# Four sequences written out instead of a loop, the last without the next one's mixer, and the input of the relative attention made ahead of the barrier

## The chip, the core and the metric

The kernel runs on one core of a Trainium2 chip. The metric is device time in microseconds (us), as the median of several runs on the chip; lower is better. Beside the runs there is one profiled execution, whose trace gives the rows below. Engines: PE is TensorE (PEld its weight loads), DVE is VectorE, ACT is ScalarE, POOL is GpSimd, and SP is SyncE, which issues most of the DMAs (SPq in the rows).

## The reference, cut to what matters

The input is four sequences of 1024 tokens with 64 features. Each goes through five layers, and the sequences do not depend on one another:

```python
h = tok_mixer(x)                   # y = (gamma * (q k^T)) v Wo, then PReLU           (called A)
h = h + rel_attention(ln(ln(h)))   # 4 heads, relative positions, softmax             (B)
h = h + causal_attention(ln(h)) ...# rotary positions, causal softmax                 (C)
h = ... + experts_of_8_top2(...)   # gated SiLU experts, of the same block            (M)
h = h + cosine_attention(ln(h))    # top 64 cosine scores of each row, then softmax   (D)
h = h + gelu_experts_top2(ln(h))   # 8 experts, top 2                                 (E)
```

All is in float32; the products that need it are made of a rounded high part and the rest (names in `_hi` and `_lo`).

## The kernel before, in words

There is one block of setup code and then a loop over the four sequences (`nc.Fori(0, B)`, L840), whose body is one block again. In a block each engine has its own program, written out in order, and the engines meet only at semaphores. At the end of a block come an all-engine barrier, the clearing of semaphores by POOL, and a second barrier. The order of the work is thus the order in which each engine's code is written.

Setup loads and splits weights and computes the mixer A of sequence 0, its PReLU and layer norm. The body then runs B, C, M, D and E of one sequence, and weaves the mixer A of the next sequence into D and E: projections (L372, L378) behind M, the products with gamma (`gate_scores`, L459 on DVE) into the rounds of D's search, the output projection (`mix_out`, L474) and the layer norm (L480 to L505) into the end of E. In the last pass this mixer works on a copy of the last sequence, and nothing reads what it makes.

Four places matter here.

**The start of B.** The body begins with the tables that B needs (`turn_cos`, `turn_sin`, L846 on SP). PE turns the normalised input `xn` (named `sq` in the rows, the same memory) with eight transposes (L1018), fills in with seven matmuls that nobody reads (`keep_busy`, L1032), ACT writes it twice (L1316 to `fm`, L1318 to `ones_stack`), DVE splits it into `b_stack` (L1590, L1593; `v_d` in the rows), and then PE starts to prepare the heads (L1042, L1043). POOL sets the two rows of ones that B's input is padded with (L944).

**The search of D.** In each of four rounds (`COUNTS`) the eight rows of scores are counted against a threshold: `BY_VECTOR = 3` of them by DVE (L1782), five by ACT (L1413). Then DVE multiplies two blocks by gamma for the next sequence (L459), and computes the next threshold from the counts (L1789 and on).

**The start of C's attention.** PE projects, then fills in with `keep_busy(14)`, and waits for the last rotary step of DVE (`C_rope` at 15) before the first scores (L1120).

**The end of E and of the body.** POOL's subtraction (L937) paces the rounds of E. After it come the sum over experts, turned back by PE (L1170), added to `h` by DVE (L1586), and the store of `h` by SP (L924):

```python
power(first_base(), lambda dve: experts_half("E", 1))
step(first_normal())
experts_sum("E").then_inc(sem("result"), 1)
```

In setup, the mixer's sum is copied by ACT, brought to other partitions by a DMA (`bring_mix`, L469), and projected by PE (L474).

Of the kernel before, what the change touches and what calls it, by code (L numbers as in the profile page):

```python
# [30 lines left out]
P = 128  # L31
# [4 lines left out]
E = 8  # L36
# [19 lines left out]
BY_VECTOR = 3  # L56
# [78 lines left out]
def build(nc, t, out):  # L135
    with ExitStack() as ctx:
# [370 lines left out]
        with nc.Block() as block:  # L507
# [8 lines left out]
            def _(pool):  # L516
# [13 lines left out]
                raise_to(len(POWERS) - 1).then_inc(sem("powered"), 1)  # L530

# [17 lines left out]
            def _(sp):  # L549
# [26 lines left out]
                sp.wait_ge(sem("A_mix_copied"), 2)  # L576
                bring_mix(sp)
                sp.wait_ge(sem("mix_loaded"), 16)

            @block.scalar  # L580
            def _(act):
# [25 lines left out]
                keep_mix(act)  # L607

            @block.vector
            def _(dve):  # L610
# [74 lines left out]
                step(first_normal())  # L685

            @block.tensor
            def _(pe):
# [22 lines left out]
                mix_out(pe, range(NC))  # L711

# [14 lines left out]
        class Attend:  # L727
# [49 lines left out]
            def tensor(self, pe, scores, values, fix=None, prepare=None, make_values=None, after_scores=None):  # L777
                for kind, x, j in self.steps:
# [23 lines left out]
                    else:  # L802
                        m, w = self.t_at[(x, j)], self.width(x, j)
                        last = 4 * (x % 2) + 3 if self.causal else NC - 1
                        if m == 0 and self.name == "D":
                            pe.wait_ge(sem("A_mix_copied"), 2)
# [33 lines left out]
        with nc.Fori(0, B) as seq:  # L840
            with nc.Block() as block:  # L841

                @block.sync
                def _(sp):
                    for dst, src in ((turn_cos, "rot_cos"), (turn_sin, "rot_sin")):
                        sp.dma_start(dst[:], t[src]).then_inc(sem("rot_loaded"), 16)  # L846
# [16 lines left out]
                    sp.wait_ge(sem("padded"), 3)  # L863
# [21 lines left out]
                    for dst, src in ((region[:, LO], "m_lo"), (region[:, HI], "m_hi")):  # L885
# [6 lines left out]
                    sp.wait_ge(sem("C_out"), 1)  # L892
                    sp.dma_start(fm2[0:D, :], t["xT"][bass.ds(seq + 1, 1)].rearrange("o d t -> (o d) t"))\
                      .then_inc(sem("x_loaded"), 16)
# [3 lines left out]
                    for s in range(NC):  # L898
                        if s >= 2:
                            sp.wait_ge(sem("A_gated"), s - 1)  # L900
                        load_gate(sp, next_tokens, s)
                    sp.wait_ge(sem("A_gated"), NC)
                    sp.wait_ge(sem("A_products"), NC)
# [7 lines left out]
                    sp.wait_ge(sem("A_mix_copied"), 2)  # L911
                    sp.wait_ge(sem("E_down"), NG + 1)
                    bring_mix(sp)
                    sp.wait_ge(sem("rot_loaded"), 32)
# [4 lines left out]
                    sp.wait_ge(sem("A_gate0"), 64)  # L919
                    sp.wait_ge(sem("A_gate1"), 64)  # L920
                    sp.wait_ge(sem("mix_loaded"), 16)
                    sp.wait_ge(sem("x_loaded"), 16)
                    sp.wait_ge(sem("result"), 1)
                    sp.dma_start(out[bass.ds(seq, 1)].rearrange("o (c p) d -> p (o c) d", p=P), h[:])\  # L924
# [3 lines left out]
                def _(pool):  # L928
# [12 lines left out]
                    for n in range(len(POWERS)):  # L941
                        if n == 0:

                            nc.gpsimd.memset(f(ones_stack[D:D + 2, :]), 1.0).then_inc(sem("padded"), 1)  # L944
                            pool.wait_ge(sem("padded"), 1)
                            nc.gpsimd.memset(f(q1[:, :, T:T + 1]), 0.0).then_inc(sem("padded"), 1)
                            pool.wait_ge(sem("padded"), 2)
                            pool.wait_ge(sem("kept"), 80)
                            nc.gpsimd.memset(f(q1_more[:, :, T:T + 1]), 0.0).then_inc(sem("padded"), 1)
                            pool.wait_ge(sem("padded"), 3)  # L950
                            nc.gpsimd.memset(f(k_content[0:D]), 0.0).then_inc(sem("padded"), 1)
                            pool.wait_ge(sem("padded"), 4)
# [14 lines left out]
                            pool.wait_ge(sem("padded"), 4)  # L967
                            nc.gpsimd.memset(fm2[D:D + 1, :], 1.0).then_inc(sem("padded"), 1)

                            pool.wait_ge(AB.s("scores"), 4 * AB.groups)  # L970
                            pool.wait_ge(sem("padded"), 5)
# [24 lines left out]
                def _(pe):  # L996
# [55 lines left out]
                    def scores_b(n):  # L1052
# [7 lines left out]
                        if n == 0:  # L1060
                            pe.wait_ge(sem("padded"), 4)
# [985 lines left out]
```

## Time and profile before

| what | value |
|---|---|
| median of 3 runs | 2233.47 us (2231.4 to 2236.28) |
| profiled execution | 2233.54 us |
| its span in the trace | 2231.8 us |
| PE busy | 1694.1 us, 76% |
| DVE busy | 1572.4 us, 70% |
| ACT busy | 1184.3 us, 53% |
| POOL busy | 491.6 us, 22% |
| mean granted clock of PE | 0.842 of full speed |

The span goes from the first to the last instruction of the trace, and 1.7 us of the execution lie around it. The shares are means over stages with different limits: no engine is busy all the time, and in each stage another wait ends last.

### The profile page before, as it was taken

The numbers are of one execution on the slowest core, as the hardware profiler recorded it, in microseconds if no ns is written. First come the engines' busy times: TensorE is split into PE (matmuls) and PEld (weight loads), VectorE is DVE, ScalarE is ACT, GpSimd is POOL, SyncE is SP. The second block draws the span as 40 slices with busy tenths as digits, with TensorE's granted clock in tenths as the row PEclk, the third lists the DMA queues.
The fourth block names the chain that finished last, engine by engine and source line by source line (L and its number), as shares of the span: only waits on it lengthen the run. The fifth ranks groups of instructions, "written<-read, shape, count | busy, mean of one in ns | idle before, by whom it ended". The sixth has DMA issues, their size and how long they took to land. (4 is left out here: it accounts for less than half of the span.)

```text
span 2231.8 us, 23080 instructions
## 1 busy us (share of the span) xinstructions
PE 1694.1 (76%) x7720; PEld 1216.4 (55%) x7720; DVE 1572.4 (70%) x2600; ACT 1184.3 (53%) x2057; POOL 491.6 (22%) x355
## 2 busy tenths in 40 slices
PE   4589877964859977974777987797386897888468
PEld 2368655623548755651545865564254785666145
DVE  5379675786568867668557967677746896766865
ACT  3147364474726636446463745456563572744646
POOL 5220001510640000421162000060154100033107
PEclk9779888787978979877887988988787897987778
DMA  7330200020041200003014020001103211000300
GB/s 284 96 93 12 85 1 5 19 108 15 6 110 48 78 15 1 5 21 111 10 45 111 12 88 1 5 19 57 66 5 91 66 47 47 1 5 20 113 10 10
DMA packets 35177, 108.49 MB, mean 49 GB/s; under 512 B 9275, under 2 KB 17789, under 8 KB 31566
## 3 DMA queue, kind: packets, MB, share of 16 engines
q1 hardware_dynamic: 33984, 103.79, 15.0%
q10 hardware_dynamic: 1053, 3.01, 0.4%
q8 instruction: 67, 1.10, 0.2%
q14 instruction: 73, 0.59, 0.1%
HBM read 71.73 MB, written 9.31 MB: 36 GB/s over the span
## 5 line engine op out<-in xcount | busy, mean ns | idle before, releaser
L829 DVE TENSOR_TENSOR probsT<-ring,probsT 128x512 fp32r<-128x512 f32 (+3 forms) x512 | 324.4, 638 | 112.8 <-ACT probsT L823 111.7
L823 ACT ACTIVATE probsT<-ring 128x512 fp32r<-128x512 f32 (+3 forms) x512 | 285.6, 558 | 200.9 <-PE ring L800 198.5
L800 PE MATMUL ring<-columns_sb,probs 128*128 128x128 f32 x1856 | 306.4, 286 | 84.5 <-ACT probs L1430 43.3
L937 POOL TENSOR_TENSOR probsT<-probs,probsT 128x512 fp32r<-128x512 f32 x224 | 291.6, 1302 | 194.3 <-ACT probsT L1282 177.6
L800 PEld LDWEIGHTS ring<-columns_sb,probs 128*128 128x128 f32 x1856 | 227.1, 146 | 172.0 <-DVE probsT L829 50.7
L1295 ACT ACTIVATE probs<-scores,nmax 128x1024 f32<-128x1024 f32 (+7 forms) x256 | 236.7, 925 | 74.5 <-DVE nmax L1511 73.4
L1511 DVE TENSOR_REDUCE nmax<-scores 128x1 f32<-128x1024 f32 (+7 forms) x256 | 252.5, 988 | 16.5 <-PE scores L1123 10.0
L501 POOL TENSOR_TENSOR st<-st,exponents 128x8 f32<-128x8 f32 (+1 forms) x25 | 51.2, 2047 | 851.8 <-DVE st L1505 691.9
L811 PE MATMUL context<-probsT,v_pad 128*128 128x512 f32 x448 | 199.9, 446 | 0.0
L1282 ACT ACTIVATE probsT<-probs 128x512 fp32r<-128x512 f32 x224 | 141.5, 632 | 89.2 <-PE context L1162 52.6
L814 PE MATMUL context<-probsT,v_pad 128*128 128x512 f32 x448 | 170.2, 380 | 0.7 <-DVE probsT L829 0.7
L1911 DVE TENSOR_TENSOR probs<-probs,ring 128x512 f32<-128x512 f32 x128 | 86.9, 686 | 85.9 <-PE ring L1151 56.4
L1012 PE MATMUL scores<-rounded,region 128*128 128x512 f32 x320 | 135.0, 422 | 9.3 <-DVE probs L1732 5.6
L1013 PE MATMUL scores<-rounded,region 128*128 128x512 f32 x320 | 131.7, 411 | 0.0
L1032 PE MATMUL ring<-k,posw_hi 128*128 128x512 f32 x352 | 128.0, 523 | 0.0
L1158 PE MATMUL context<-probsT,region 128*128 128x512 f32 x224 | 103.2, 461 | 26.1 <-POOL probsT L937 24.9
L1413 ACT ACTIVATE unread<-probs,cut 128x1024 f16<-128x1024 f32 x80 | 90.8, 1136 | 41.0 <-DVE cut L1804 24.9
L1120 PE MATMUL scores<-q_late,q 128*128 128x512 f32 (+1 forms) x192 | 75.4, 454 | 45.2 <-ACT probs L1295 23.8
L1032 PEld LDWEIGHTS ring<-k,posw_hi 128*128 128x128 f32 x352 | 89.5, 264 | 22.3
L400 PE MATMUL context<-a_retained,f_tok 128*64 128x512 f32 x128 | 69.6, 676 | 41.8 <-DVE a_retained L459 41.8
L1162 PE MATMUL context<-probsT,region 128*128 128x512 f32 x224 | 93.9, 419 | 0.0
L972 POOL MEMSET q_late<- 64x1024 f32 x4 | 3.8, 949 | 387.4 <-PE ring L1079 387.4
(369 smaller groups left out, 3740.1 us busy)
## 6 DMA issues: line engine op xcount, KB each, us to landing
region<-kept_m_hi SPq DMA_DIRECT2D x4, 2304.0 KB, 11.6
a_gate<-in_gateT SPq DMA_DIRECT2D x16, 512.0 KB, 3.4
halves<-in_gateT SPq DMA_DIRECT2D x16, 512.0 KB, 4.4
region<-kept_e_hi SPq DMA_DIRECT2D x4, 2048.0 KB, 9.3
region<-kept_m_lo SPq DMA_DIRECT2D x4, 1536.0 KB, 6.5
q_late<-q SPq DMA_DIRECT2D x16, 256.0 KB, 4.1
region<-kept_e_lo SPq DMA_DIRECT2D x4, 1024.0 KB, 4.7
region<-region SPq DMA_DIRECT2D x12, 256.0 KB, 4.5
```

The source lines that it names most:

```text
L800: ins = nc.tensor.transpose(R[k % 2][:, chunk(a)], probs[:, x % 2, a, chunk(j)], ident[:])
L811: nc.tensor.matmul(C[x % 2][:, w:HALF], values(x, j), probsT[:, 0, m % SPLIT, w:HALF], start=(x < 2 and j == 0), stop=False, skip_group_ch ...
L814: nc.tensor.matmul(C[x % 2][:, w:HALF], values(x, j), probsT[:, 1, m % SPLIT, w:HALF], start=False, stop=(x >= self.groups - 2 and j == last),
L823: nc.scalar.activation(probsT[:, 0, m % SPLIT, w:HALF], R[k % 2][:, w:HALF], ACT.Copy)\
L829: nc.vector.tensor_tensor(probsT[:, 1, m % SPLIT, w:HALF], R[k % 2][:, w:HALF], f(probsT[:, 0, m % SPLIT, w:HALF]), ALU.subtract).then_inc ...
L937: nc.gpsimd.tensor_tensor(probsT[:, 1, n % SPLIT, :], hidden[:, n % 3, :], f(probsT[:, 0, n % SPLIT, :]), ALU.subtract)\
L1012: mm(bank, hi, x_stack[:, half(j)], start=True, stop=False)
L1013: return mm(bank, lo, x_stack[:, half(j)], start=False, stop=True)
L1032: mm(R[1][:], posw_hi[:, 0, 0:P], k1[:, half(k % 2)], start=True, stop=True)
L1282: return fn(dst, src, ACT.Copy)
L1295: fn(probs[:, g % 2, a, 0:w], att.bank("S", x, 0)[:, 0:w], ACT.Exp, bias=nmax[:, x:x + 1], accum_out=rsum[:, x:x + 1])\
L1511: v.tensor_reduce(nmax[:, n:n + 1], att.bank("S", n, 0)[:, 0:width], X, ALU.max, negate=True)\
```

## The change

1. The loop becomes a Python loop, so that the body is in the program four times (`for seq in range(B)`), and addresses that hung on the loop's register are constants.
2. The last body leaves out the mixer of a next sequence on all engines (`if more:`), and there DVE counts four rows a round and ACT four (`BY_VECTOR = {True: 3, False: 4}`).
3. Turning, rounding and padding of B's input move from the start of the body to the end of the one before (and to the end of setup), ahead of the barrier: `turn_next` into the other score bank `S[1]`, `stack_next_by_scalar`, `stack_next_by_vector` and `pad_next`. The fill is now six matmuls, and setup has none.
4. The tables of B are loaded behind C (and in setup right ahead of `bring_mix`) by `load_turns`, no longer at the start of the body.
5. The fill ahead of C's attention is five parts of four matmuls, one behind each of the rotary steps 10 to 14, where it was one part of 14.

```diff
-BY_VECTOR = 3
+BY_VECTOR = {True: 3, False: 4}
...
+        def turn_next(pe):
+
+            for c in range(NC):
+                ins = nc.tensor.transpose(S[1][0:D, chunk(c)], xn[:, c, :], ident[:])
+            ins.then_inc(sem("x_turned"), 1)
+
+        def stack_next_by_scalar(act, turned):
+
+            act.wait_ge(sem("x_turned"), turned)
+            act.wait_ge(sem("A_out"), 1)
+            for dst in (fm, ones_stack):
+                nc.scalar.activation(dst[0:D, :], S[1][0:D, :], ACT.Identity, bias=affine[:, 1:2], scale=affine[:, 0:1])\
+                    .then_inc(sem("B_fm"), 1)
+
+        def stack_next_by_vector(dve):
+
+            dve.wait_ge(sem("B_fm"), 1)
+            nc.vector.tensor_copy(b_stack[0:D, :], fm[0:D, :]).then_inc(sem("B_fm"), 1)
+            dve.wait_ge(sem("B_fm"), 3)
+            nc.vector.tensor_tensor(b_stack[D:P, :], fm[0:D, :], f(b_stack[0:D, :]), ALU.subtract)\
+                .then_inc(sem("B_fm"), 1)
+
+        def pad_next(pool, powers):
+
+            pool.wait_ge(sem("powered"), powers)
+            pool.wait_ge(sem("A_out"), 1)
+            nc.gpsimd.memset(f(ones_stack[D:D + 2, :]), 1.0).then_inc(sem("padded"), 1)
+
+        def load_turns(sp):
+
+            for dst, src in ((turn_cos, "rot_cos"), (turn_sin, "rot_sin")):
+                sp.dma_start(dst[:], t[src]).then_inc(sem("rot_loaded"), 16)
+
...
                 sp.wait_ge(sem("A_mix_copied"), 2)
+                load_turns(sp)
                 bring_mix(sp)
                 sp.wait_ge(sem("mix_loaded"), 16)
+                sp.wait_ge(sem("rot_loaded"), 32)
...
                 mix_out(pe, range(NC))
+                pe.wait_ge(sem("normalised"), 1)
+                turn_next(pe)
+                pe.wait_ge(sem("B_fm"), 4)
+                pe.wait_ge(sem("padded"), 1)
...
-        with nc.Fori(0, B) as seq:
+        for seq in range(B):
+            AD.woven = more = seq < B - 1
+            by_vector_rows = BY_VECTOR[more]
...
-                    for dst, src in ((turn_cos, "rot_cos"), (turn_sin, "rot_sin")):
-                        sp.dma_start(dst[:], t[src]).then_inc(sem("rot_loaded"), 16)
...
+                    if more:
+                        sp.wait_ge(sem("C_out"), 1)
+                        load_turns(sp)
+                        sp.dma_start(fm2[0:D, :], t["xT"][seq + 1:seq + 2].rearrange("o d t -> (o d) t"))\
+                          .then_inc(sem("x_loaded"), 16)
...
-                    turn(xn, sem("x_turned"))
-                    keep_busy(7)
-                    pe.wait_ge(sem("B_fm"), 4)
-                    pe.wait_ge(sem("padded"), 1)
...
-                    keep_busy(14)
+                    for n in range(10, 15):
+                        pe.wait_ge(sem("C_rope"), n)
+                        keep_busy(4)
                     pe.wait_ge(sem("C_rope"), 15)
...
-                        retain_tokens(pe, next_tokens, "A_gated")
+                        if more:
+                            retain_tokens(pe, next_tokens, "A_gated")
...
                     sum_by_token("E")
+                    if more:
+                        pe.wait_ge(sem("normalised"), 5)
+                        pe.wait_ge(sem("E_activated"), 2 * NG)
+                        turn_next(pe)
+                        keep_busy(6)
+                        pe.wait_ge(sem("B_fm"), 4)
+                        pe.wait_ge(sem("padded"), 7)
...
-                        for s in range(2 * k, 2 * k + 2):
-                            gate_scores(dve, next_tokens, s)
+                        if more:
+                            for s in range(2 * k, 2 * k + 2):
+                                gate_scores(dve, next_tokens, s)
...
+                    if more:
+                        step(v.tensor_scalar(shift, shift, -1.0 / D, None, ALU.mult))
+                        step(centered())
+                        squares_of(xc[:])
+                        power(first_base(), lambda dve: experts_half("E", 1))
+                        first_normal().then_inc(sem("normalised"), 1)
+                    else:
+                        experts_half("E", 1)
                     experts_sum("E").then_inc(sem("result"), 1)
+                    if more:
+                        stack_next_by_vector(dve)
```

Three places show how the order moves. The rows give line, operation, output and input, and shape; the branches are those that each engine takes at the ends of blocks. On TensorE, at the end of the body and the start of the next, before the change (the first three rows end the body, and behind its last branch the program goes on at L995 again):

```order
L1170 MATMUL scores<-columns_sb,halves 128x64 x8
L841 UNCONDITIONAL_BRANCH
L840 COMPARE_AND_BRANCH
...
L1018 MATMUL scores<-columns_sb,sq 64x128 x8
L1032 MATMUL ring<-k,posw_hi 128x512 x7
L1042 MATMUL scores<-ones_stack,posw_lo 128x512
```

And the same place of the change, between the first sequence and the second:

```order
L1216 MATMUL scores<-columns_sb,halves 128x64 x8
L501 MATMUL scores<-columns_sb,sq 64x128 x8
L1080 MATMUL ring<-k,posw_hi 128x512 x6
L885 UNCONDITIONAL_BRANCH
L1043 UNCONDITIONAL_BRANCH
L1086 MATMUL scores<-ones_stack,posw_lo 128x512
```

The transposes and the fill now stand ahead of the end of the block, the conditional branch back is gone, and the first work behind the barrier is the first matmul of B's preparation.

On SyncE, the DMAs at the end of setup, before the change and then with it:

```order
L574 DMA kept_qk_lo<-qk_lo 64x768 x2
L469 DMA fm<-mix_kept 64x1024
L507 UNCONDITIONAL_BRANCH
L840 UNCONDITIONAL_BRANCH
L843 UNCONDITIONAL_BRANCH
L846 DMA turn_cos<-in_rot_cos 128x1024
L846 DMA turn_sin<-in_rot_sin 128x1024
```

```order
L608 DMA kept_qk_lo<-qk_lo 64x768 x2
L529 DMA turn_cos<-in_rot_cos 128x1024
L529 DMA turn_sin<-in_rot_sin 128x1024
L469 DMA fm<-mix_kept 64x1024
L540 UNCONDITIONAL_BRANCH
L887 UNCONDITIONAL_BRANCH
```

The two tables, which came behind the barrier, are now issued ahead of the DMA of the mixer's sum (`fm<-mix_kept`), in the same queue.

On VectorE, one round of D's search in the last sequence (the second of the four), before and then with the change:

```order
L1782 TENSOR_SCALAR unread_70,cut<-probs,cut 128x1024 x3
L459 TENSOR_TENSOR a_retained_56<-scores0,a_gate_57 128x1024
L459 TENSOR_TENSOR a_retained_56<-scores1,halves 128x1024
L1789 TENSOR_SCALAR cut<-cut 128x3
L1791 TENSOR_SCALAR cut<-cut 128x5
L1795 TENSOR_SCALAR cut<-cut 128x8
```

```order
L1829 TENSOR_SCALAR unread_70,cut<-probs,cut 128x1024 x4
L1837 TENSOR_SCALAR cut<-cut 128x4
L1839 TENSOR_SCALAR cut<-cut 128x4
L1843 TENSOR_SCALAR cut<-cut 128x8
L1844 RECIPROCAL cut<-cut 128x8
```

Three counts and two products by gamma become four counts.

## Rows read from the trace of the kernel before

**Rows 1.** The page's head: span and instructions.
```profile
span 2231.8 us, 23080 instructions
```

**Rows 2.** Timeline, third body to fourth: start us, us, engine, line, operation [idle before].
```profile
1691.03 0.69 DVE L505 TENSOR_TENSOR sq<-xc,st 128x512 f32<-128x512 f32 x1 [0.60 <-POOL st L501]
...
1692.69 0.41 SPq L924 DMA_DIRECT2D out<-h  x1
1695.08 0.94 POOL L944 MEMSET ones_stack<- 2x1024 f32 x1 [4.07 <-POOLq L1938]
...
1698.42 1.91 PE L1018 MATMUL scores<-columns_sb,sq 128*64 128x128 f32 x8 [7.25 <-issue]
...
1699.99 3.14 PE L1032 MATMUL ring<-k,posw_hi 128*128 128x512 f32 x7
1700.38 1.20 ACT L1316 ACTIVATE fm<-scores,projections_sb 64x1024 f32<-64x1024 f32 x1 [1.23 <-PE scores L1018]
...
1703.98 0.51 PE L1042 MATMUL scores<-ones_stack,posw_lo 128*128 128x512 f32 x1 [0.85 <-DVE v_d L1593]
```

**Rows 3.** Timeline, end of setup to the first body.
```profile
88.88 0.69 DVE L505 TENSOR_TENSOR sq<-xc,st 128x512 f32<-128x512 f32 x1 [1.77 <-POOL st L501]
...
93.62 1.88 PE L1018 MATMUL scores<-columns_sb,sq 128*64 128x128 f32 x8 [11.33 <-PEq L719]
...
99.14 0.50 PE L1042 MATMUL scores<-ones_stack,posw_lo 128*128 128x512 f32 x1 [0.65 <-DVE v_d L1593]
```

**Rows 4.** Timeline, the mixer's sum brought over in setup.
```profile
75.76 0.48 SPq L469 DMA_DIRECT2D fm<-mix_kept  x1
...
78.61 3.67 PE L474 MATMUL context<-projections_sb,fm 65*128 65x64 f32 x16 [3.30 <-DMA fm<-mix_kept]
```

**Rows 5.** DMA issues of the page: count, KB each, median us to landing.
```profile
a_gate<-in_gateT SPq DMA_DIRECT2D x16, 512.0 KB, 3.4
halves<-in_gateT SPq DMA_DIRECT2D x16, 512.0 KB, 4.4
...
turn_sin<-in_rot_sin SPq DMA_DIRECT2D x4, 512.0 KB, 6.5
```

**Rows 6.** Windows around the fourth start: us, engines' busy time, granted clock (PEclk), DMA.
```profile
1696.00:1700.00 4.00, 1.57 (x9) 1.32 (x9) 0.00 (x0) 1.28 (x1) 0.66 (x4) 0.50 0.96 324
1704.00:1708.00 4.00, 3.59 (x17) 2.73 (x18) 2.75 (x3) 0.27 (x1) 0.00 (x0) 1.00 0.08 18
```

**Rows 7.** Timeline of VectorE, first and last round of the last search.
```profile
2066.32 1.28 DVE L1782 TENSOR_SCALAR_CACHE_REDUCE unread<-probs,cut 128x1024 f16<-128x1024 f32 x1
...
2067.53 1.27 DVE L1782 TENSOR_SCALAR_CACHE_REDUCE unread<-probs,cut 128x1024 f16<-128x1024 f32 x1
...
2072.26 0.16 DVE L1789 TENSOR_SCALAR cut<-cut 128x3 f32<-128x3 f32 x1
...
2089.82 1.28 DVE L1782 TENSOR_SCALAR_CACHE_REDUCE unread<-probs,cut 128x1024 f16<-128x1024 f32 x1
...
2095.70 0.16 DVE L1789 TENSOR_SCALAR cut<-cut 128x3 f32<-128x3 f32 x1
```

**Rows 8.** Timeline, VectorE at the end of the last body.
```profile
2226.94 0.69 DVE L505 TENSOR_TENSOR sq<-xc,st 128x512 f32<-128x512 f32 x1 [0.60 <-POOL st L501]
```

**Rows 9.** Timeline, TensorE ahead of C's attention in the last sequence.
```profile
1878.25 3.44 PE L1032 MATMUL ring<-k,posw_hi 128*128 128x512 f32 x14
...
1886.63 0.48 PE L1120 MATMUL scores<-q_late,q 128*128 128x128 f32 x1 [4.94 <-DVE q_late L1671]
```

**Rows 10.** One line's instructions, third and fourth sequence: ns min/median/max, first and last start.
```profile
L1123 PE MATMUL scores<-future_sb,ident_bf x32: 229/230/330, 1355.2 to 1412.8; 128*128 128x128 bf16 x32
...
L1123 PE MATMUL scores<-future_sb,ident_bf x32: 229/230/330, 1886.9 to 1945.1; 128*128 128x128 bf16 x32
```

**Rows 11.** Windows: first 14 us of C's attention, third and fourth sequence.
```profile
1355.20:1369.20 14.00, 10.02 (x41) 6.38 (x41) 9.54 (x18) 7.97 (x20) 0.00 (x0) 0.65 0.01 2
1886.90:1900.90 14.00, 10.91 (x36) 6.83 (x36) 9.64 (x18) 7.92 (x20) 0.00 (x0) 0.51 0.01 2
```

More of the change, by code:

```diff
@@ L804, in tensor @@
                         last = 4 * (x % 2) + 3 if self.causal else NC - 1
-                        if m == 0 and self.name == "D":
+                        if m == 0 and self.name == "D" and self.woven:
                             pe.wait_ge(sem("A_mix_copied"), 2)
@@ L1211, in _ @@
                     ins.then_inc(sem("D_turned_unit"), 1)
-                    value_tokens(pe)
+                    if more:
+                        value_tokens(pe)
                     pe.wait_ge(sem("D_unit_split"), 2)
@@ L1266, in _ @@
                             down("E", n - SPLIT, NG, e_down)
-                        if n in MIX_OUT_ROUNDS:
+                        if more and n in MIX_OUT_ROUNDS:
                             if n == MIX_OUT_ROUNDS[0]:
@@ L1400, in _ @@
                     copy(d_hi, S[0][:]).then_inc(sem("D_unit_hi"), 1)
-                    copy_values(act)
+                    if more:
+                        copy_values(act)
                     for x in range(NC):
@@ L1408, in _ @@
                         act.wait_ge(sem("D_threshold"), k + 1)
-                        for x in range(BY_VECTOR, NC):
-                            turn = (NC - BY_VECTOR) * k + x - BY_VECTOR
+                        for x in range(by_vector_rows, NC):
+                            turn = (NC - by_vector_rows) * k + x - by_vector_rows
                             if turn >= 3:
@@ L1423, in _ @@
                             fn(apart_far[BY_POOL.index(n)], apart[n], ACT.Relu, scale=-FAR).then_inc(sem("D_apart"), 1)
-                    keep_mix(act)
+                    if more:
+                        keep_mix(act)
                     def sparse_exp(x):
@@ L1462, in _ @@
                     experts_sum("E", NG, [1])
+                    if more:
+                        stack_next_by_scalar(act, 5)
                 @block.vector
@@ L1742, in _ @@
                     step(v.reciprocal(bases[:, 1], bases[:, 0]))
[L1743 removed]
+                    power(v.tensor_tensor(bases[:, 1], bases[:, 1], total, ALU.mult), (lambda dve: split_queries(dve, next_tokens)) if more else None)
                     scaled(f_tok[:], xc[:], roots[:, 0]).then_inc(sem("normalised"), 1)
@@ L1777, in _ @@
                         now, after, of_now, of_before = threshold[k % 2], threshold[(k + 1) % 2], inverse[k % 2], inverse[(k + 1) % 2]
-                        for n in range(BY_VECTOR):
-                            turn = BY_VECTOR * k + n
+                        for n in range(by_vector_rows):
+                            turn = by_vector_rows * k + n
                             if turn >= 3:
```

124 lines of the change are left out of this document (56 added, 68 removed).

## The prediction

> **What bounds the kernel now.** I first read the page's head [rows 1] and the engines' shares: PE, the busiest, works three quarters of the span, so nothing here is worth its busy time, and each edit must be priced at its own place. The profiled execution of 2233.54 us is the span of 2231.8 plus 1.7 around it. It stands 0.07 above the median of the runs shown, 2233.47, so I take the span's sums for the median's without a correction. A measurement of this kernel tells about 0.2%, 4.5 us, from no change: faster is below some 2229.0, slower above some 2237.9.
>
> Next I read the timeline across the boundary between two passes [rows 2]. The reader is to see one chain with no other work beside it: DVE ends `xn` at 1691.03 + 0.69 = 1691.72, and PE starts the heads of B at 1703.98, 12.26 us later. In it lie the barrier (SP ends its last issue at 1693.10, POOL is first behind at 1695.08, so 1.98), then 3.34 in which PE waits for "issue" while POOL and SP have long gone on (1695.08 to 1698.42), then 1.96 from PE's first transpose to ACT's `fm` (1700.38) and 3.60 from there to the first matmul. Then I read the same place at the end of setup [rows 3], where no branch goes back: `xn` ends at 89.57, PE starts at 93.62, the heads at 99.14. The windows [rows 6] give the clock: 0.50 of full speed (1.2 GHz) while PE turns and fills, 1.00 (2.4 GHz) once the heads are under way. Last came the places of the other edits: the bringing of the mix in setup [rows 4], DVE in the last search [rows 7], and PE ahead of C's attention [rows 9 to 11].
>
> **The change part by part.**
>
> *The three boundaries between sequences.* The conditional branch back is gone, and with it, I take it, the 3.34 of PE's "issue". The chain behind `xn` keeps its length, since the same instructions run in the same order: 1.96 + 3.60, and 0.06 for the wake of PE by `xn`'s semaphore, together 5.62. DVE's addition to `h` (0.69) runs beside PE's transposes, and the store of `h` is issued beside ACT's first write, so neither adds. The memset of the padding (0.94) is released with `xn` and ends under the transposes and `fm`; without that cover it would cost at most itself. Behind the chain comes the barrier, 1.98, and 0.1 to the first matmul. That is 7.70 for 12.26: 4.56 less, three times, **-13.7**. Queued behind PE's new wait for `b_stack` is nothing but the end of the block, so no other work is held up. ACT's table load (in the trace it lies beside the transposes) stays beside them or moves under E's sum; DVE's two splits end the block as well.
>
> *The boundary between setup and the first body* has no branch back to lose. It is the same two pieces in the other order: about 5.5 of work (93.62 to 99.14) and 4.05 of barrier (89.57 to 93.62) [rows 3]. There are five more semaphores to clear in setup. No row shows a clear; between nothing and the 2.07 by which the two barriers differ (4.05 against 1.98) I take a small **+0.3**, since most of that difference is there already.
>
> *The tables ahead of the mixer's sum, in setup.* Now PE starts 2.85 after the issue of `bring_mix` (75.76 to 78.61 [rows 4]), and waits for nothing else. With the change two tables of 512 KB stand ahead of it in SP's queue. Pairs of that size land 3.4 (the first) and 4.4 (the second) after their issues [rows 5], and one issue takes 0.41 [rows 2]: so the second lands 4.8 after the start. By the same pair 512 KB take about 4.4 + 0.4 - 3.4 = 1.4, and the sum's 256 KB behind them 0.7: it lands at 5.5, **+2.7** and straight on the path, since all of setup waits for it. Bounds: two issues alone, +0.8, if the transfers share the engines freely; +4.8 if the second table is as slow as `turn_sin` is today (0.4 + 6.5 + 0.7 - 2.85). The row at which I stand, the pair of `in_gateT`, is the nearest in size and on the same queue. In the bodies the tables are loaded behind C with D still to come, so their transfer is covered; uncovered, it would be the 6.5 of the row.
>
> The Trainium skill, DMA: Bandwidth & Descriptors, section Queues, rings and completion order, speaks against this part: on each of the 16 engines descriptors are consumed in the order of the ring, though a later one may complete sooner. By that rule alone the sum would come behind both tables, and the estimate stays at +2.7; were it not so, +0.8. The later landing of the second of a pair agrees [rows 5].
>
> *The clock at the start of B.* Today's fill runs at the low level (seven matmuls in 3.14, 0.45 each [rows 2], against 14 in 3.44, 0.245 each, at the high one [rows 9]), and behind it the heads start at 1.00 [rows 6]. Now PE is idle through the barrier, behind the fill, and behind setup there is no fill at all. So I expect the first of the 12 stages of four matmuls in which the heads are prepared (four heads, three each) at 1.2 GHz: 4 x (0.45 - 0.245) = 0.8, once in each of four sequences, **+3.2**. Bounds: nothing, if the clock survives 2 us of idling, and 2.4 a sequence (three stages), 9.6, if it is slow to come back. I choose one stage, since today the clock is up behind about 3 us of fill, and PE can do as much within the first two stages.
>
> The Trainium skill, TensorE: Matmul & The Clock Gate, section HAM oscillation — how this bites in real kernels, speaks against the change here: between bursts of work an idle gap sets the clock back, and each burst begins cold. PE's 0.50 behind its idle 7.25 us agrees [rows 2, 6]. By the rule the +3.2 stands; without it the term is nothing.
>
> *The fill ahead of C's attention.* PE idles 4.94 between its fill and the first scores [rows 9]. The five parts spread 20 matmuls over that gap, each behind a rotary step that DVE makes anyway; the last part, 4 x 0.245 or 4 x 0.45, has DVE's last step as its cover, and costs up to 0.8 if that step is shorter. What the clock is worth here shows in two sequences of the same code: at 0.65 in the first 14 us [rows 11] 32 instructions of one line take 57.6 from first to last, at 0.51 58.2 [rows 10]. So 0.6 a sequence, **-2.4**; bounds nothing and 2 us a sequence, for 14 us nearer to 1.00 (0.6 for 0.14 of clock, three times that for 0.4 to 0.5): -8.
>
> *The search of D in the last sequence.* From DVE's second count to the first step of the threshold it is 5.94 in the first round and 5.88 in the last [rows 7]. The products by gamma go. There remain three further counts at 1.21 (2066.32 to 2067.53), the last of 1.28, and little more: 3 x 1.21 + 1.28 + 0.1 = 5.0. ACT has one row fewer, so it isn't late. 0.9 in each of four rounds, **-3.6**; the bound is nothing, if a count's result is read back slower.
>
> *The end of the last body.* `xn` no longer stands ahead of the sum over experts [rows 8]: **-0.7**. The rest of the woven mixer in the last body lay beside E, whose rounds POOL paces: nothing, with up to 1 us either way for PE's clock in D and E, which then has less to do.
>
> Sum: -13.7 + 0.3 + 2.7 + 3.2 - 2.4 - 3.6 - 0.7 = -14.2: 2233.5 - 14.2 = **2219.3**.
>
> **The rivals.** *The stall stays.* The blocks still end with unconditional branches, and PE might need its 3.34 behind these too. For it speaks that the trace names no cause but "issue". Against it: at the end of setup PE goes through such branches and is at work 4.05 after `xn`, where the branch back costs it 6.70 (1691.72 to 1698.42) [rows 2, 3]. It would give back 10.0: 2229.3, about at the edge of no change. The Trainium skill, Runtime: NRT & Kernel Launch, section Instruction fetch mechanics, states the rule on which this rests: a taken branch whose target isn't among the pages held waits for the fetch of it. By it the 3.34 would come back wherever the blocks' ends are that far apart in the program, and the time would be that of this rival.
>
> *The fill in C works in full.* Five parts keep PE at 2.4 GHz from the start of C's attention: 2 us a sequence instead of 0.6, 5.6 more: 2213.7. For it speaks a clock of 0.51 to 0.65 there today [rows 11]; against, that the matmuls then wait for DVE and ACT, which are busy 9.6 and 8.0 of the same 14 us.
>
> *Slower: the clock stays down through the heads of B.* If the idle barrier leaves PE at 1.2 GHz for many of the 12 stages, each costs 0.8. Beyond the one counted, 18.6 us bring 2219.3 to 2237.9, 4.65 a sequence: from about seven stages in all on, the change is slower; with all 12 it is 2219.3 + 4 x 11 x 0.8 = 2254.5. Against it: the high level is there within 6 us of the low one today [rows 6].
>
> **How the numbers follow.** The forecast case 0.73, the stall that stays 0.10, the full fill 0.10, the low clock 0.05, others 0.02. The predicted time is that of the forecast case. Its own range: below, clock 3.2, fill 5.6 and tables 1.9, taken together as independent, 6.7; above, clock 6.4, fill 2.4, tables 2.1 and search 3.6, 8.0; and for the moments at which the clock changes in other stages, 0.6 a place as in [rows 10], a few us either way. That is about 2211 to 2228. The range that is to hold 8 in 10 reaches a little to the rivals: 2209 to 2229. Faster by over 0.2%: the forecast case, the full fill, and a share of the stall's, 0.86; within: most of the stall and part of the low clock, 0.09; slower 0.05.
>
> **What would show it.** Behind the barrier PE's first instruction should be a matmul of the heads within 0.5 of POOL's first; a wait of some 3 us for "issue" there means the stall stays. From `xn`'s end to that matmul 7.7. In setup the output projection should start 5 to 6 after the first table's issue. The granted clock in the first 2 us of the heads should be 0.5, and 1.0 soon after. In the last search the first threshold step should come 5.0 after the second count. In C's attention the 32 instructions should span about 57. The prediction would be wrong if the memset, ACT's table load or the tables appear as the last wait of a boundary, or if the interior of a sequence, which I leave alone but for the fill, moves by several us with the clock.

## The result, and the profile after

| kernel | median (us) | ratio to before, 95% interval |
|---|---|---|
| before | 2232.43 (2231.15 to 2236.28, 4 runs) | |
| changed | 2208.82 (2205.83 to 2210.83, 4 runs) | 0.989 (0.9871 to 0.991) |

The change makes the kernel 23.6 us faster. The forecast was 2219.3, and the time lies 0.2 below the lower end of its range. The four runs differ by 5 us among themselves, so it is not the 0.2 that wants a reason, but the 10.5 us between the forecast and the time.

The page's head of the changed kernel, against [rows 1]:

```profile
span 2209.0 us, 22789 instructions
```

The span is 22.8 shorter. The boundary between the third and the fourth body, as a timeline of the changed kernel (columns as in [rows 2]):

```profile
1679.15 0.69 DVE L538 TENSOR_TENSOR sq<-xc,st 128x512 f32<-128x512 f32 x1 [0.61 <-POOL st L534]
1679.17 0.95 POOL L524 MEMSET ones_stack<- 2x1024 f32 x1
...
1679.90 1.92 PE L501 MATMUL scores<-columns_sb,sq 128*64 128x128 f32 x8 [0.61 <-DVE sq L538]
1680.53 0.40 SPq L972 DMA_DIRECT2D out<-h  x1
...
1681.46 2.84 PE L1080 MATMUL ring<-k,posw_hi 128*128 128x512 f32 x6
1681.85 1.20 ACT L509 ACTIVATE fm<-scores,projections_sb 64x1024 f32<-64x1024 f32 x1 [4.03 <-PE scores L501]
...
1684.17 1.22 DVE L517 TENSOR_TENSOR v_d<-fm,v_d 64x1024 fp32r<-64x1024 f32 x1 [0.41 <-ACT ones_stack L509]
...
1687.17 0.48 PE L1086 MATMUL scores<-ones_stack,posw_lo 128*128 128x512 f32 x1 [2.87 <-PEq L1991]
...
1687.42 0.11 POOL L992 MEMSET q<- 128x2 f32 x1 [7.30 <-POOLq L1991]
```

`xn` ends at 1679.84, the heads start at 1687.17: 7.33 in place of 12.26. PE starts 0.25 ahead of POOL here and 0.04 behind it at the other two boundaries, and the wait of its first matmul is put down to the barrier (PEq), no longer to "issue", which is time in which an engine waited for nothing that the profile shows. The barrier takes 1.78 from the end of DVE's last split (1685.39). The memset of the padding ends at 1680.12, and the store of `h` lies beside the turning. The three boundaries became 5.1, 5.4 and 4.9 us shorter.

The end of setup (columns as before):

```profile
73.48 0.35 SPq L529 DMA_DIRECT2D turn_cos<-in_rot_cos  x1
73.87 0.43 SPq L529 DMA_DIRECT2D turn_sin<-in_rot_sin  x1
74.35 0.48 SPq L469 DMA_DIRECT2D fm<-mix_kept  x1
80.30 3.67 PE L474 MATMUL context<-projections_sb,fm 65*128 65x64 f32 x16 [7.27 <-DMA fm<-mix_kept]
90.57 0.69 DVE L538 TENSOR_TENSOR sq<-xc,st 128x512 f32<-128x512 f32 x1 [1.77 <-POOL st L534]
...
101.16 0.76 PE L1086 MATMUL scores<-ones_stack,posw_lo 128*128 128x512 f32 x1 [7.93 <-PEq L761]
```

The output projection starts 6.82 behind the first issue, where it was 2.85 [rows 4]: 4.0 more. From `xn`'s end (91.26) to the heads it is 9.90, before 9.57 [rows 3]: 0.3 more. Setup as a whole grew by 2.0 and not by 4.3, because it came to the first of these issues 2.3 earlier in this profile (73.48 against 75.76), at a place that the change leaves alone.

The first 3.4 us of the heads in the four sequences (windows: stretch, its length, busy time and instructions of PE, PEld, DVE, ACT and POOL, granted clock, DMA share, GB/s):

```profile
101.20:104.60 3.40, 3.40 (x8) 2.49 (x9) 1.23 (x1) 0.00 (x0) 0.56 (x3) 0.50 0.77 154
...
629.10:632.50 3.40, 3.40 (x9) 2.54 (x10) 1.22 (x1) 0.00 (x0) 0.58 (x3) 0.54 0.77 154
...
1155.90:1159.30 3.40, 3.38 (x8) 2.49 (x9) 1.22 (x1) 0.00 (x0) 0.62 (x3) 0.50 0.77 154
...
1687.20:1690.60 3.40, 3.40 (x9) 2.53 (x10) 1.23 (x1) 0.00 (x0) 0.64 (x3) 0.54 0.77 157
```

PE is at 1.2 GHz there, where it was at the high level [rows 6]. The fill ahead of the barrier did raise the clock, but for nothing. Of the next two stretches the first lies in the barrier and the second in the heads:

```profile
1684.30:1687.10 2.80, 0.01 (x1) 0.00 (x0) 1.09 (x1) 0.00 (x0) 0.00 (x0) 1.00 0.00 0
1687.60:1690.80 3.20, 3.20 (x9) 2.35 (x8) 1.35 (x2) 0.00 (x0) 0.51 (x2) 0.50 0.83 169
```

The high level came near the end of the fill, stood while PE had nothing to do, and was gone by the first matmuls of the heads. At the other two boundaries it is the same (1.00 from 626.30 to 629.10 and from 1152.00 to 1154.80).

The first round of the last search on VectorE, and TensorE ahead of C's attention in the last sequence:

```profile
2050.72 1.28 DVE L1829 TENSOR_SCALAR_CACHE_REDUCE unread<-probs,cut 128x1024 f16<-128x1024 f32 x1
...
2055.64 0.17 DVE L1837 TENSOR_SCALAR cut<-cut 128x4 f32<-128x4 f32 x1
```

```profile
1864.29 6.02 PE L1080 MATMUL ring<-k,posw_hi 128*128 128x512 f32 x20 [1.10 <-DVE work L1734]
1871.51 0.33 PE L1164 MATMUL scores<-q_late,q 128*128 128x128 f32 x1 [1.20 <-DVE q_late L1717]
```

From the first count (the prediction calls it the second) to the first step of the threshold it is 4.92, before 5.94 [rows 7]. PE's idle time ahead of the scores is 1.20, before 4.94 [rows 9].

The largest thing that the prediction does not name stands in the middle of D. Behind the search DVE reads a value, and a branch skips a repair that this data does not need and goes on at the products `probs` (L1900; L1852 before). Written out, this branch stands in the program four times, once in each copy of the body. These are the answers on that one line, first of the kernel before and then of the changed one (instructions, then what ended DVE's idle time ahead of them: us in total, times):

```profile
L1852 DVE SCALAR_TENSOR_TENSOR probs<-probs,cut x32: 1275/1277/1285, 518.5 to 2137.1; 128x1024 f32<-128x1024 f32 x32
its engine sat idle before it (us, times) until:
  issue: 13.1, 4
```

```profile
L1900 DVE SCALAR_TENSOR_TENSOR probs<-probs,cut x32: 1274/1278/1285, 516.8 to 2114.9; 128x1024 f32<-128x1024 f32 x32
its engine sat idle before it (us, times) until:
  issue: 6.8, 2
  DVE repeat L1896: 1.9, 2
```

The same instructions wait some 3.3 for "issue" in each of four passes before, and 3.4 in only two of the four copies now; in the other two it is 1.0. As a timeline of VectorE, the first copy and the second:

```profile
516.84 2.48 DVE L1900 SCALAR_TENSOR_TENSOR probs<-probs,cut 128x1024 f32<-128x1024 f32 x2 [3.48 <-issue]
```

```profile
1043.70 2.48 DVE L1900 SCALAR_TENSOR_TENSOR probs<-probs,cut 128x1024 f32<-128x1024 f32 x2 [0.96 <-DVE repeat L1896]
```

I compared the two traces stretch by stretch, from the same instruction to the same instruction:

| stretch | forecast | profile after less before |
|---|---|---|
| three boundaries | -13.7 | -15.4 |
| setup: its end / all of it | +3.0 | +4.3 / +2.0 |
| heads and scores of B | +3.2 | +4.2 |
| C's attention and M | -2.4 | -3.2 |
| last search of D | -3.6 | -4.6 |
| D behind the branch | none | -3.9 |
| end of the last body | -0.7 | -0.9 |
| all else | none | -1.0 |
| sum | -14.2 | -22.8 |

"D behind the branch" goes from the making of the value that is read to the end of D's attention. DVE's wait itself is 4.4 shorter (13.1 to 8.7 in the answers above); 0.5 of that is lost again behind it.

### The profile page after: what moved, and what is told of

Read it like the earlier page. It is cut to its first block and busy times, and to the rows that moved or that the text cites. A ratio compares the mean times of both kernels' runs of the same rounds, so it can differ in the third digit from the quotient of the medians.

```text
span 2209.0 us, 22789 instructions
## 1 busy us (share of the span) xinstructions
PE 1671.8 (76%) x7630; PEld 1208.3 (55%) x7630; DVE 1559.4 (71%) x2588; ACT 1173.1 (53%) x2042; POOL 489.3 (22%) x354
## 5 line engine op out<-in xcount | busy, mean ns | idle before, releaser
L1465 ACT ACTIVATE unread<-probs,cut 128x1024 f16<-128x1024 f32 x76 | 86.3, 1136 | 40.5 <-DVE cut L1852 24.3
L856 PEld LDWEIGHTS context<-probsT,v_pad 128*128 128x128 f32 x448 | 86.8, 194 | 3.9 <-DVE probsT L871 3.3
```

What stands on the lines that cost most here:

```text
L856: nc.tensor.matmul(C[x % 2][:, w:HALF], values(x, j), probsT[:, 1, m % SPLIT, w:HALF], start=False, stop=(x >= self.groups - 2 and j == last),
```

## The experiments

In this section the near side means B's input made ahead of the barrier, as in the change, and the far side the same work behind it, as before. Theory: writing the loop out does more than remove PE's wait at the boundaries; it also places D's branch anew, and so takes its wait out of two copies. The near side gives about as much as it costs. Rival: the terms on record with other sizes, and nothing in D. "Before" in this section is the median of the kernel before in the same group of runs: 2232.8 (e1 to e4), 2232.7 (e5 to e8, on another chip than the rest), 2230.8 (e9 to e12).

**e1, the loop written out, alone.** (The two addresses that hung on the loop's register become constants.)

```diff
-        with nc.Fori(0, B) as seq:
+        for seq in range(B):
```

> The kernel before with its loop written out four times and nothing else changed (the last body keeps the woven mixer). Theory: PE's wait of 3.34 us for issue behind each of three boundaries goes (-10.0), and the skipping branch of the search in D, which costs DVE 2.8 us in the loop, costs some 0.4 in two of the four copies, as in the changed kernel (-2.0 each, -4): 14 us less than before, some 2218. Rival, by the prediction on record: the boundaries alone, 10 less, some 2222, with the branch in D at 2.8 in every copy. Second rival: the wait stays behind forward branches too, 2232.

Measured: 2218.12, ratio 0.993 (0.9914 to 0.9947), 14.7 less. PE and POOL now begin together behind the barrier:

```profile
1687.42 0.94 POOL L944 MEMSET ones_stack<- 2x1024 f32 x1 [3.59 <-POOLq L1938]
...
1687.46 1.89 PE L1018 MATMUL scores<-columns_sb,sq 128*64 128x128 f32 x8 [3.46 <-PEq L1938]
```

The boundaries are 4.0 each shorter by this alone: the forward branches at the ends of blocks do not bring the wait back. D's branch waits in the first and third copy only (7.1 us, 2 times, for issue). That the median meets the expected sum is partly luck: in this profile E is also 4.5 shorter, at a granted clock of about 0.91 in three sequences where the kernel before has 0.88, and C's attention and M are 2.8 longer, and nothing of these was edited.

**e2, the near side, in the loop.** The loop stays, with the body's `more` true in every pass; the fill in C stays in one part.

```diff
-        for seq in range(B):
-            AD.woven = more = seq < B - 1
+        with nc.Fori(0, B) as seq:
+            AD.woven = more = True
```

> The kernel before with only the input of B made ahead of the barrier and its tables loaded early; the loop stays, and the last pass makes an input that nothing reads. Theory: each of three boundaries is 1.7 us shorter (-5.1), setup 2.3 longer, the first matmuls of B slower by the clock (4.2 over four sequences), and the end of the last pass 5 longer by the unread input: 6 us more than before, some 2238; PE's wait of 3.3 for issue stands behind the barrier. Rival: that wait goes too, since the first work behind the barrier is another: 4 us less than before, 2228.

Measured: 2239.78, ratio 1.0036 (1.0022 to 1.005), 7 more.

```profile
1698.72 1.22 DVE L517 TENSOR_TENSOR v_d<-fm,v_d 64x1024 fp32r<-64x1024 f32 x1 [0.41 <-ACT ones_stack L509]
1702.00 0.11 POOL L992 MEMSET q<- 128x2 f32 x1 [7.33 <-POOLq L1989]
...
1705.23 0.79 PE L1086 MATMUL scores<-ones_stack,posw_lo 128*128 128x512 f32 x1 [6.36 <-issue]
```

PE is 3.23 behind POOL (3.33 and 4.07 at the other two boundaries): the wait comes with the branch back, whichever of the two pieces of work stands behind it. D's branch, too, waits in all four passes.

**e3, the near side undone in the changed kernel.** Turning, rounding, padding, tables and a fill of seven stand behind the barrier again (excerpt).

```diff
+                    turn_next(pe)
+                    keep_busy(7)
+                    pe.wait_ge(sem("B_fm"), 4)
...
-                        turn_next(pe)
-                        keep_busy(6)
-                        pe.wait_ge(sem("B_fm"), 4)
```

> The changed kernel with the input of B made behind the barrier again, and its tables loaded there (turning, rounding, padding and a fill of seven as before the change); all else as changed. Theory: the three boundaries are 1.7 us longer each (+5.1), setup 2.3 shorter, and the clock at B's start gives back 4.2: 1.4 less than the changed kernel, no difference that can be told, some 2207. Rival: moving this work is what shortens the boundaries, by 4.6 to 5 each: 14 us more than the changed kernel, some 2222.

Measured: 2206.62, ratio 0.9887 (0.9868 to 0.9907): 2.2 less than the changed kernel, within what the runs differ by. The move gives nothing that can be told.

**e4, the usual path of D's search first.** The two bodies change places; the repair is left out below.

```diff
-                    with dve.If(dve.value_load(repeat[0:1, 0:1]) != 0):
+                    with dve.If(dve.value_load(repeat[0:1, 0:1]) == 0):
+                        for n in range(SPARSE_FIRST):
+                            only_chosen(n)
+                    with dve.Else():
...
-                    with dve.Else():
-                        for n in range(SPARSE_FIRST):
-                            only_chosen(n)
```

> The changed kernel with the two paths of the search in D exchanged: the path that is taken on this data stands right behind the branch, and the repair that is not needed stands behind it. Theory: DVE's wait of 2.8 us behind the branch in the first and third copy is for instructions that lie far on in the program; with the usual path next it is gone in all four: 4 to 5 us less than the changed kernel, some 2204. Rival: reading the value and branching is what costs, wherever the path stands: no difference, 2209.

Measured: 2203.99, ratio 0.9875 (0.9857 to 0.9894), 4.8 less than the changed kernel. The wait for issue is gone in all four copies:

```profile
L1900 DVE SCALAR_TENSOR_TENSOR probs<-probs,cut x32: 1273/1278/1285, 515.5 to 2105.4; 128x1024 f32<-128x1024 f32 x32
its engine sat idle before it (us, times) until:
  DVE repeat L1896: 2.3, 4
```

**e5, the fill in C in one part.**

```diff
-                    for n in range(10, 15):
-                        pe.wait_ge(sem("C_rope"), n)
-                        keep_busy(4)
+                    keep_busy(14)
```

> The changed kernel with the fill ahead of C's attention in one part of 14 matmuls as before the change, all else as changed. Theory: the clock in C is set by the moment at which it changes, not by this fill; in the changed kernel's profile the stretch from the first to the last score of C's attention is as long as before (0.04 us less over four sequences): no difference, 2209 within 3. Rival, the prediction on record: the five parts are worth 0.6 a sequence, 2211; if in full, 2 a sequence, 2217.

Measured: 2213.21 (2206.53 to 2218.57), ratio 0.991 (0.9886 to 0.9934), 4.4 more than the changed kernel. That speaks against my theory of no difference, but the intervals overlap (the changed kernel's is 0.9871 to 0.991); e11 and e12 repeat the test.

**e6, three counts on VectorE in the last search.**

```diff
-BY_VECTOR = {True: 3, False: 4}
+BY_VECTOR = {True: 3, False: 3}
```

> The changed kernel with three rows counted by VectorE and five by ScalarE in the last sequence's search too; the woven mixer stays out there. Theory: ScalarE's fifth row, 1.14 us, ends each round instead of VectorE's fourth: of the 4.6 us that the last search became shorter, most is given back, about 1 us a round, 2213. Rival: the two products by gamma alone made the round long, and with three counts VectorE is done after 3.9 us: the round falls further, 4 us less than the changed kernel, 2205.

Measured: 2213.02 (2206.35 to 2219.04), ratio 0.9912 (0.9887 to 0.9936), 4.2 more than the changed kernel; the intervals overlap, and the trace decides. ScalarE's fifth row ends the round, and DVE waits for it (the middle row):

```profile
2053.01 1.28 DVE L1829 TENSOR_SCALAR_CACHE_REDUCE unread<-probs,cut 128x1024 f16<-128x1024 f32 x1
...
2058.81 0.17 DVE L1839 TENSOR_SCALAR cut<-cut 128x5 f32<-128x5 f32 x1 [1.91 <-ACT unread L1465]
...
2060.00 1.28 DVE L1829 TENSOR_SCALAR_CACHE_REDUCE unread<-probs,cut 128x1024 f16<-128x1024 f32 x1
```

This first round takes 6.99 (2053.01 to 2060.00), in the changed kernel 6.18 (2050.72 to 2056.90), and before the change 7.20 (2066.32 to 2073.52). Over the whole search the kernel without the products by gamma, but with three counts, gains 1.4 of the 4.6; the row moved from ScalarE to VectorE gives the rest.

**e7, the mixer's sum ahead of the tables in setup.**

```diff
+                bring_mix(sp)
                 load_turns(sp)
-                bring_mix(sp)
```

> The changed kernel with the mixer's sum brought over ahead of B's two tables in setup instead of behind them. Theory: the output projection starts 2.85 us after the issue, as before the change, and not 6.8 as in the changed kernel's profile; setup ends 4 us earlier: 2205. Rival: something else in setup holds the output projection, or the tables then land too late for the end of setup: 2209 or more.

Measured: 2207.29 (2200.55 to 2211.93), ratio 0.9886 (0.9861 to 0.9911), 1.5 less than the changed kernel, which the runs cannot tell from nothing. The step itself is shown:

```profile
76.38 0.48 SPq L469 DMA_DIRECT2D fm<-mix_kept  x1
76.90 0.59 SPq L529 DMA_DIRECT2D turn_cos<-in_rot_cos  x1
77.53 0.62 SPq L529 DMA_DIRECT2D turn_sin<-in_rot_sin  x1
79.35 3.68 PE L474 MATMUL context<-projections_sb,fm 65*128 65x64 f32 x16 [3.42 <-DMA fm<-mix_kept]
```

The projection starts 2.97 behind the first of the three issues, not 6.82. In this profile setup came to that issue 2.9 later than in the changed kernel's (76.38 against 73.48), so that of the 3.85 only 0.95 is left.

**e8, a longer repair that is never executed.**

```diff
+                        for n in range(160):
+                            v.memset(chosen, 2 * TAKEN).then_inc(taken, 1)
+                            dve.wait_ge(taken, at + 4 + n)
+                        at += 160
                         v.memset(chosen, 2 * TAKEN).then_inc(taken, 1)
```

> The changed kernel with 160 more instructions in the repair of D's search that is skipped on this data, and that are therefore never executed. Theory: DVE's wait of 2.8 us behind the branch depends on how far on in the program the usual path stands; with the longer repair between them it is there in all four copies, not in the first and third alone: 4 to 5 us more than the changed kernel, 2213.5. Rival: instructions that are not executed cost nothing, and the difference between the copies comes from elsewhere: 2209, with the same two copies waiting.

Measured: 2216.29 (2209.84 to 2219.11), ratio 0.9929 (0.9906 to 0.9951), 7.5 more than the changed kernel.

```profile
L1900 DVE SCALAR_TENSOR_TENSOR probs<-probs,cut x32: 1273/1276/1285, 518.2 to 2118.9; 128x1024 f32<-128x1024 f32 x32
its engine sat idle before it (us, times) until:
  issue: 13.7, 4
```

All four copies wait again, 5.0 us more in all than the 8.7 of the changed kernel. The rest of the 7.5 lies within the spread of the runs. Nothing that is executed differs; the length of the program between branch and target does (160 memsets, each with its wait), and the place of what follows. Length alone is not what counts, as in the changed kernel two copies of the same length wait and two do not.

**e9 to e12, what beats both kernels, and the fill again.** e9 is e4 with e7, e10 is e3 with e4; e11 and e12 are these with the fill in one part (edit as in e5).

> The changed kernel with the usual path of D's search first and the mixer's sum ahead of the tables in setup. Theory: both gains add, 4.8 and about 2 to 4 of the 4 that the profile of setup shows: 2201. Rival: they do not add, since the moments at which the clock changes move with each: 2204 or more.

> The changed kernel with the usual path first and the input of B made behind the barrier again. Theory: the input's place is worth nothing once the branch back is gone (1 us less at each of three boundaries, given back by the clock at B's start and in setup): as e9, 2201 to 2202. Rival: with the mixer's sum ahead of the tables the near side wins by the three boundaries: 3 us more than e9.

> As e9, with the fill ahead of C's attention in one part of 14. Theory: five parts are worth 1 us a sequence, seen not in C's attention but in the stretch behind it and in M: 4 us more than e9. Rival: the difference of 4.4 between the kernel with one part and the changed one was noise: as e9.

> As e10, with the fill ahead of C's attention in one part of 14. Theory: 4 us more than e10. Rival: as e10.

Measured: e9 2198.97, ratio 0.9857 (0.9831 to 0.9883); e10 2198.30, ratio 0.9849 (0.9822 to 0.9876); e11 2202.74, ratio 0.9875 (0.9844 to 0.9907), 3.8 above e9; e12 2204.12, ratio 0.9874 (0.9843 to 0.9905), 5.8 above e10. With e5 that is three pairs, 4.4, 3.8 and 5.8, all the same way: the five parts are worth some 4 to 5 us, though only in the last pair do all runs of the one kernel lie above those of the other. Both best kernels are 7 to 10 us faster than the changed one (9.9 and 10.5 by the medians; less by the ratios, as the kernel before was 2 us faster in this group), and near or far side makes no difference between them.

## Why the prediction was right or wrong

**The step that failed** is the one in its last part: "the interior of a sequence, which I leave alone but for the fill". Writing out a body was costed as if it changed nothing inside it. PE's wait for "issue" behind the branch back was read and priced; the same kind of wait of DVE in D, 13.1 us over the span, was not looked for. With the loop written out it is there in two copies instead of four passes. That is worth 3.9 in the profile, the largest part of the 8.6 that the profile moved beyond the sum. e1 shows it without the rest of the change, e8 brings it back in all copies, e4 takes it out of all. The prediction did name a move of the interior as a sign against it, but only by the clock. The rest of the 8.6 is terms of the sum with a wrong size, a setup that ran 2.3 faster ahead of its edit, and 1.0 with no cause shown.

**The boundaries.** The mechanism was right: 7.33 against 7.70 forecast. Of the 5 us, e1 gives 4.0 to the branch back and leaves 1.1 to the near side; the prediction had 3.34 and 1.2. The term was 1.7 too small over three boundaries. I read one boundary for all, and its 3.34 is the smallest of the three waits (3.51 from 627.14 to 630.65 and 3.79 from 1162.72 to 1166.51 at the others). And I counted PE's wait from POOL's start, where POOL was late too: from the end of SP's last issue to POOL's first instruction it is 1.66 in e1 (1685.76 to 1687.42) against 1.98 [rows 2], half of what was missing. The +0.3 for the boundary behind setup came out as forecast.

**The stall stays** was a rival at 0.10. At the ends of blocks it doesn't (e1), but in D a branch that only goes forward came with a wait of 3.3 in two copies, so the argument from the end of setup, that PE goes through such branches without a stall, does not hold for every forward branch. The Trainium skill, Runtime: NRT & Kernel Launch, section Instruction fetch mechanics, puts such a cost on a taken branch whose target is not among the pages held. The traces agree: the wait is there in two copies of four, in all four with the longer repair in between (e8), in none with the usual path next (e4). Which pages were held, no trace shows.

**The tables in setup.** Late as forecast, by 4.0 instead of 2.7, within the bounds. The pair of `in_gateT` that I took for a measure was too fast: the second table landed 5.3 behind its issue, where that pair has 4.4 [rows 5], and the sum lands some 1.1 behind it, where I had 0.7. In all it lands 5.9 behind its own issue (74.35 to 80.30), 3.1 more than without the tables ahead (75.76 to 78.61 [rows 4]).

**The clock at B's start.** The first stages run at 1.2 GHz as forecast, and for longer than the one stage that I chose. By the last matmul of the heads the changed kernel is 7.0 behind over four sequences (1.0 in the first, 1.9 to 2.1 in the others), where 3.2 were forecast; the scores of B give 2.8 of that back, which leaves the 4.2 of the table. So the number came near by this, and the term at its own place was less than half of what it measured. The forecast had the idle barrier take the clock away. The windows above show another course: the high level that the fill brought stood through most of the barrier, and fell about when the heads began. Nor does the 0.50 that I read behind PE's idle 7.25 us [rows 2, 6] show that this gap brought it. The kernel before was at the low level ahead of the gap already, while PE still worked:

```profile
1688.00:1692.00 4.00, 2.39 (x10) 1.36 (x10) 2.83 (x6) 0.59 (x1) 1.64 (x1) 0.50 0.00 0
```

Over the profiles of the nine kernels with the near side heads and scores take 3.4 to 8.1 more than before, 5.8 on average; over the four with the far side written out 0.4 to 4.1, 1.7 on average. So on average the near side costs 4 by the clock, and gains 3 at the boundaries, though the two groups overlap. What decides is not the side alone: e10, on the far side, has the high level in its first stages,

```profile
98.20:101.60 3.40, 3.01 (x15) 2.17 (x13) 2.46 (x3) 0.00 (x0) 0.00 (x0) 1.00 0.84 176
```

and e3, with the same code at this place, the low one in three of four sequences:

```profile
1154.80:1158.20 3.40, 3.40 (x8) 2.49 (x9) 1.22 (x1) 0.00 (x0) 0.00 (x0) 0.50 0.98 198
```

In these three sequences of e3 the clock rises 3.6 to 3.9 behind the first matmul of the heads, in e10 0.3 to 1.4 ahead of it. Why it rises at the one moment or the other stays open.

**The fill in C.** Forecast 2.4, measured 4 to 5 by three pairs of medians. The 32 instructions that were to show it span 57.5 and 57.9, nearly as before [rows 10], so the sign that I named was the wrong one (third sequence, then fourth):

```profile
L1167 PE MATMUL scores<-future_sb,ident_bf x32: 229/230/330, 1339.5 to 1397.0; 128*128 128x128 bf16 x32
...
L1167 PE MATMUL scores<-future_sb,ident_bf x32: 229/230/330, 1871.7 to 1929.6; 128*128 128x128 bf16 x32
```

The clock in the first 14 us did rise, from 0.65 and 0.51 [rows 11] to 0.76 and 0.63 (fourth sequence, then third):

```profile
1871.50:1885.50 14.00, 10.31 (x36) 6.58 (x36) 9.92 (x18) 8.00 (x20) 0.00 (x0) 0.63 0.00 0
1339.30:1353.30 14.00, 9.81 (x39) 6.07 (x40) 9.79 (x18) 7.99 (x20) 0.00 (x0) 0.76 0.01 1
```

From the first score of C to the sum of M the eight kernels with five parts take 556.6 over four sequences on average (553.8 to 558.1), the six with one part 559.4 (553.4 to 563.1). So what gain the profiles show lies behind the attention and in M, and it is smaller than the spread within a group: that the fill is worth 4 to 5 rests on the medians, and how it acts is not shown.

**The search** gave 4.6 for 3.6, with products and row as forecast. With the change each round takes 4.92 from the first count to the threshold, as forecast; but the prediction took two rounds of before, the first and the last, for all four, and the second lasted 6.64 (2073.52 to 2080.16 in the trace of before). **The end of the last body** gave 0.9 for 0.7.

**The range.** Its lower end held the named terms and a few us for the clock, and nothing for a wait that I had not read; and every error but two (the tables, the clock at B's start) went the same way.

## What to carry to other kernels

When a loop is written out, look for every wait for "issue" in all engines, not only at the branch back: a branch inside the body that skips rarely used code costs too, and what it costs depends on where the copy lies. Put the usual path right behind such a branch; here that was worth 5 us. Moving a chain to the other side of a barrier gained only what then runs beside it (1 us a boundary here), and left TensorE to start at the low clock. The fill that raised the clock ahead of the barrier was wasted here.

## What the runs showed of the hardware that was not expected

One branch of VectorE over skipped code came with 3.5 us of idle time in one copy and 1.0 in the next, for the same instructions (3.48 and 0.96 in the timelines above). On TensorE the branch back of a loop came with 3.2 to 4.1 us behind POOL's start (e2; 3.3 to 3.8 in the kernel before), and a branch to the very next block with 0.04 (e1). Two tables of 512 KB put ahead of a 256 KB transfer in SP's queue made it land 5.9 us behind its issue, in place of 2.8 (before) and 2.9 (e7). The granted clock of TensorE stood at 1.00 for 2.8 us of a barrier in which it had nothing to do, and was at 0.50 once it worked again (the windows of the changed kernel).
